# New slots for the state space layer between the expert steps of a two-layer network

### What does this kernel compute?

```python
x = L0_attn_x
x = _layernorm(x + attention(x, 16 heads of 128, causal))
x = _layernorm(x + moe0(x))         # 32 experts of width 96, top 6, and a shared one of 192
x = _layernorm(x + ssm(x))          # below
x = _layernorm(x + moe1(x))         # 16 experts of width 176, top 4 in 2 of 4 groups, and a shared one of 352

def ssm(x):
    gate, hBC, dt = jnp.split(x @ in_proj_w.T, [E, E + CONV_DIM], axis=-1)
    h, Bm, Cm = split(_silu(causal_conv4(hBC) + conv_b))
    dt = jax.nn.softplus(dt + dt_bias)
    # state space scan over the sequence, 8 heads of 64, state of 64
    y = scan(h * dt, exp(A * dt), Bm, Cm) + D * h
    yf = y * jax.nn.silu(gate)
    yn = norm_w * (yf * jax.lax.rsqrt(jnp.mean(yf * yf, -1) + EPS))
    return yn @ out_proj_w.T
```

### What was edited?

A pair has 34 slots instead of 32, and its last slot is 58 instead of 54. The steps of a slot move against each other, the two heads of a bank stand in neighbouring slots (16, 17, 20, 21, ... instead of 15, 17, 19, ...), and four mix buffers are used instead of three. The first norm of every pair turns both halves in one slot into two banks (it did so for pair 0 only; for the others it turned them one after the other through one bank, two slots apart). One pause tick before the routed blocks is left out, the scattering of quad 1 starts at tick 100 instead of 104, and MARKS is laid anew. Before the change the first block is tick 114, after it 113.

```diff
-PAUSES = 2
+PAUSES = 1
-SCATTERED = {0: [78 + v for v in range(QUAD_ROWS)], 1: [B0 - 10 + v // 2 for v in range(QUAD_ROWS)]}
+SCATTERED = {0: [78 + v for v in range(QUAD_ROWS)], 1: [100 + 5 * v // 8 for v in range(QUAD_ROWS)]}
-PAIR_SLOTS = 32
-END = 54
+PAIR_SLOTS = 34
+NORM, END = -6, 58
-MARKS = (-6, 28), (0, 33), (23, 54), (82, 103), (95, B0), (142, K0), (FRONT[-1] + END, K0 + 8)
+MARKS = (NORM, 28), (0, 33), (28, 54), (34, 58), (62, 80), (68, 84), (96, 106), (102, 110), (104, B0), (152, K0), (FRONT[-1] + END, K0 + 7)
-def norm_slot(p, c):
-    return -6 + 2 * c if p else -3
-def norm_slots(p):
-    return range(norm_slot(p, 0) - 3, norm_slot(p, 0))
-        IN_RING, DECAY_RING, MIXES = 3, 2, 3
+        IN_RING, DECAY_RING, MIXES = 3, 2, 4
@@ norm_banks
-            if n == 1 and q == 0:
+            if n == 1:
                 return A_BANK, B_BANK
@@ scalar: high parts of the norms, gate scores
-                    for c in range(DC):
-                        if o == norm_slot(p, c) + 1:
+                    if o == NORM + 4:
+                        for c in range(DC):
                             ln_high(1, p, c)
-                        if o == 40 + 2 * c:
+                        if o == 42 + 2 * c:
                             ln_high(2, p, c)
...
@@ vector
-                        if o == 35 + b:
+                        if o == 36 + b:
                             out_add(p, b)
-                    if o == 34:
+                    if o == 35:
                         out_scales(p)
-                    if o == 36:
+                    if o == 37:
                         ln_stats(p, out_added, QUAD * (p + 1))
-                    if o == 37:
+                    if o == 38:
                         ln_root(p)
-                    if o == 38:
+                    if o == 39:
                         ln_rows(2, p)
-                        if o == 40 + 2 * c:
+                        if o == 42 + 2 * c:
                             ln_low(2, p, c)
-                    if o == 46:
+                    if o == 48:
                         gate_read(L1, p)
-                    if o == 48:
+                    if o == 50:
                         gate_choose(L1, p)
-                    if o == 50:
+                    if o == 53:
                         if p in ROUTED_QUADS:
                             rows_placed(p)
...
-                    if o == norm_slots(p)[2]:
+                    if o == NORM + 2:
                         ln_rows(1, p)
-                        if o == norm_slot(p, c) + 1:
+                    if o == NORM + 4:
+                        for c in range(DC):
                             ln_low(1, p, c)
@@ tensor
-                    for c in range(DC):
-                        if o == norm_slot(p, c):
-                            if p == 0:
-                                pe.wait_ge(o_added, LAST_OUT)
-                            elif c:
-                                pe.wait_ge(lnT_lo[1], DC * p + 1)
-                            elif p == 1:
-                                pe.wait_ge(logit_read, QUADS)
-                            elif p == 2:
-                                pe.wait_ge(rank_read, 1)
-                            else:
-                                pe.wait_ge(rows_known, 1)
+                    if o == NORM + 3:
+                        if p:
+                            pe.wait_ge(silu_gate_ready, EJ * p)
+                        else:
+                            pe.wait_ge(o_added, LAST_OUT)
+                        for c in range(DC):
                             ln_turn(1, p, c)
                     if o == 0:
-                        if p:
-                            pe.wait_ge(silu_gate_ready, EJ * p)
                         pe.wait_ge(lnT_lo[1], DC * (p + 1))
                         project(p, JOB_DT)
-                        if o == 15 + 2 * hd:
+                        if o == 16 + 2 * hd - hd % 2:
                             products(p, hd)
-                    if o == 33:
+                    if o == 34:
                         squares(p)
-                        if p < PAIRS - 1:
-                            pe.wait_ge(lnT_lo[1], DC * (p + 2))
+                        if p == 0:
+                            pe.wait_ge(logit_read, QUADS)
+                        elif p == 1:
+                            pe.wait_ge(rank_read, 1)
+                        elif p == 2:
+                            pe.wait_ge(rows_known, 1)
                         else:
                             pe.wait_ge(combT_copied, turn_no(L1, p))
                         project_out(p, 0)
-                    if o == 35:
+                    if o == 36:
                         project_out(p, 1)
-                        if o == 39 + 2 * c:
+                        if o == 41 + 2 * c:
                             if c:
                                 pe.wait_ge(lnT_lo[2], DC * p + 1)
                             ln_turn(2, p, c)
-                    if o == 49:
+                    if o == 52:
                         pe.wait_ge(logit_read, QUADS + p + 1)
                         if p in ROUTED_QUADS:
                             rank(p)
                         else:
                             gate_turn(L1, p)
...
```

More of the change, by code:

```diff
@@ L227 @@
         SLOTS_AT.setdefault(_i, []).append((_p, _g - _front))
-def norm_slot(p, c):
-    return -6 + 2 * c if p else -3
-def norm_slots(p):
-    return range(norm_slot(p, 0) - 3, norm_slot(p, 0))
 def slots_at(i):
-    return [(p, o) for p, o in SLOTS_AT.get(i, ()) if norm_slots(p)[0] <= o < END]
+    return [(p, o) for p, o in SLOTS_AT.get(i, ()) if NORM <= o < END]
 def program(nc, x_rows, x_cols, attn_w, l0_gate, l1_gate, w_all, l1_w, ssm_cols, out_w, out):
@@ L749, in _ @@
                             decay_load(p, hd)
-                    if o == 51 and p not in ROUTED_QUADS:
+                    if o == 54 and p not in ROUTED_QUADS:
                         comb_store(L1, p)
@@ L1148, in _ @@
                     for c in range(DC):
-                        if o == 40 + 2 * c:
+                        if o == 42 + 2 * c:
                             ln_high(2, p, c)
-                    if o == 44:
+                    if o == 46:
                         gate_logits_copy(L1, p)
-                    if o == 47:
+                    if o == 49:
                         gate_score(L1, p)
@@ L1623, in _ @@
                     if p == ROUTED_QUADS[-1]:
-                        if o == 51:
+                        if o == 54:
                             table()
-                        if o == 53:
+                        if o == 56:
                             rows_read()
@@ L1648, in _ @@
                             taps(p, k)
-                    if o == norm_slots(p)[0]:
+                    if o == NORM:
                         ln_stats(p, y_added, 2 * (p + 1))
-                    if o == norm_slots(p)[1]:
+                    if o == NORM + 1:
                         ln_root(p)
-                    if o == norm_slots(p)[2]:
+                    if o == NORM + 2:
                         ln_rows(1, p)
-                    for c in range(DC):
-                        if o == norm_slot(p, c) + 1:
+                    if o == NORM + 4:
+                        for c in range(DC):
                             ln_low(1, p, c)
@@ L2072, in _ @@
                             ln_turn(2, p, c)
-                    if o == 43:
+                    if o == 45:
                         gate_logits(L1, p)
-                    if o == 45:
+                    if o == 47:
                         gate_logits_turn(L1, p)
-                    if o == 49:
+                    if o == 52:
                         pe.wait_ge(logit_read, QUADS + p + 1)
@@ L2082, in _ @@
                             gate_turn(L1, p)
-                    if o == 49 and p == ROUTED_QUADS[-1]:
+                    if o == 52 and p == ROUTED_QUADS[-1]:
                         count()
-                    if o == 52 and p == ROUTED_QUADS[-1]:
+                    if o == 55 and p == ROUTED_QUADS[-1]:
                         rows_turn()
```

### Where does the old version spend its time?

How to read it: one execution, slowest core, us unless ns; L and a number is a source line. 1 busy time by engine, 2 the same in 40 slices (tenths; PEclk the granted TensorE clock), 3 DMA queues, 4 the chain that set the end, 5 groups by cost and what they waited for, 6 DMA issues and landing times.

```text
span 1656.3 us, 29805 instructions
## 1 busy us (share of the span) xinstructions
PE 1569.7 (95%) x9861; PEld 1378.1 (83%) x9861; DVE 1105.7 (67%) x2931; ACT 741.1 (45%) x1901; POOL 545.6 (33%) x366
## 2 busy tenths in 40 slices
PE   7999999999999979999999999999979999999997
PEld 5988888898888868888887888787768989788886
DVE  5878878787877775556557669655764653477533
ACT  5666656666665543434322433243325433322221
POOL 2322223232322004323355236633640120276242
PEclk9999999999999999999999999999999999999999
DMA  8455446545453016666675567555656886677663
GB/s 291 159 216 182 177 153 221 198 172 215 168 190 140 1 53 210 191 196 195 199 227 160 168 193 229 163 159 173 197 191 192 265 268 221 218 232 235 222 193 105
DMA packets 126120, 312.10 MB, mean 188 GB/s; under 512 B 15190, under 2 KB 35454, under 8 KB 124990
## 3 DMA queue, kind: packets, MB, share of 16 engines
q1 hardware_dynamic: 122941, 302.35, 55.4%
q0 software_dynamic: 3072, 8.39, 1.5%
HBM read 231.22 MB, written 78.94 MB: 187 GB/s over the span
## 4 chain that ended last, share of the span: by engine, by line
PE 49%; issue 21%; DVE 13%; POOL 10%; ACT 4%; DMA 1%; SPq 1%; DVEq 0%; POOLq 0%; another core or an unknown queue 0%; ACTq 0%
PE psum L507 43%; POOL act_sb L831 7%; POOL mix L849 2%; PE psum L1719 2%; DVE s_sb L1310 1%; PE psum L1730 1%; ACT p_sb L964 1%; POOL xs L861 1%; PE psum L1709 1%; ACT kT_hi L923 1%; PE psum L1924 1%; DVE s_sb L1308 1%; DVE kT_lo L1192 1%; DVE pT_lo L1325 1%; DVE x L1338 1%
## 5 line engine op out<-in xcount | busy, mean ns | idle before, releaser
L507 PE MATMUL psum<-xT_hi,gu_w 128*128 128x512 f32 x1264 | 433.9, 404 | 4.6 <-DVE act_sb L1450 4.2
L831 POOL TENSOR_TENSOR act_sb<-act_sb,comb 128x512 f32<-128x512 f32 x140 | 232.9, 1664 | 496.2 <-DVE act_sb L1450 495.2
L1005 ACT ACTIVATE gated<-psum 128x512 f32<-128x512 f32 (+1 forms) x160 | 95.7, 598 | 499.8 <-PE psum L507 494.1
L1450 DVE TENSOR_TENSOR act_sb<-psum,gated 128x512 f32<-128x512 f32 (+1 forms) x160 | 110.4, 690 | 292.8 <-PE psum L507 269.8
L507 PEld LDWEIGHTS psum<-xT_hi,gu_w 128*128 128x128 f32 x1264 | 240.7, 190 | 63.3 <-issue 5.7
L507 PE MATMUL psum<-xT_lo,gu_w 128*128 128x512 f32 x632 | 252.1, 399 | 0.0
L787 POOL TENSOR_TENSOR split_stage<-raw_stage,split_stage 128x768 fp32r<-128x768 f32 x56 | 103.0, 1839 | 352.3 <-ACT split_stage L913 352.3
L507 PEld LDWEIGHTS psum<-d_w,act_hi 128*128 128x128 f32 x1280 | 173.7, 188 | 15.7 <-issue 2.1
L507 PE MATMUL psum<-d_w,act_hi 128*128 128x256 f32 x1280 | 179.0, 282 | 0.4 <-ACT act_hi L1013 0.4
L507 PEld LDWEIGHTS psum<-xT_lo,gu_w 128*128 128x128 f32 x632 | 120.3, 190 | 22.6
L962 ACT ACTIVATE p_sb<-s_sb,neg_max 128x128 f32<-128x128 f32 x128 | 51.6, 403 | 171.8 <-DVE neg_max L1310 171.8
(11 more groups left out here) (252 smaller groups left out, 3813.8 us busy)
## 6 DMA issues: line engine op xcount, KB each, us to landing
gu_w<-w_split SPq DMA_DIRECT2D x160, 512.0 KB
w_split<-split_stage SPq DMA_DIRECT2D x56, 768.0 KB, 4.0
d_w<-w_split SPq DMA_DIRECT2D x160, 256.0 KB
bw<-l_w SPq DMA_DIRECT2D x47, 480.0 KB
raw_stage<-w_all SPq DMA_DIRECT2D x56, 384.0 KB, 4.5
xs<-zeros SPq DMA_DIRECT2D x14, 1536.0 KB, 7.8
decay_all<-decay_dram SPq DMA_DIRECT2D x32, 384.0 KB, 5.4
in_w<-w_split SPq DMA_DIRECT2D x40, 256.0 KB, 4.1
```

Source lines behind the costliest of these rows:

```text
L507: last = nc.tensor.matmul(out_ap, w, m, start=start and n == 0, stop=stop and n == len(pairs) - 1, **kw)
L831: pool.tensor_tensor(act_sb[:, s % 2, :], act_sb[:, s % 2, :], comb[:, comb_block(s) % 2, :], ALU.mult).then_inc(comb_done, 1)
L1005: act.activation(gated[to, s % 2, :], psum[0:to.stop - to.start, G_BANK, :], ACT.Silu).then_inc(gated_ready, 1)
L1450: dve.tensor_tensor(act_sb[r, s % 2, :], psum[r, G_BANK if packed(s) else U_BANK, :], gated[r, s % 2, :], ALU.mult).then_inc(t_ready, 1)
```

### How fast was the old version?

| what | value |
|---|---|
| median time of the kernel, 3 runs | 1657.74 us |
| time of the profiled execution | 1658.34 us |
| its span | 1656.3 us |
| mean granted TensorE clock | 0.984 |
| TensorE matmul busy | 1569.7 us, 95% |
| VectorE busy | 1105.7 us, 67% |
| ScalarE busy | 741.1 us, 45% |
| GpSimd busy | 545.6 us, 33% |

### Did it help?

New time over old: 0.9962, so close to no change.

The kernel became faster, but by little: 1650.61 us (median of 13 runs, 1644.88 to 1653.64) against 1656.81 us (13 runs of the kernel before, 1654.51 to 1659.84). The ratio is 0.9962, with a 95% interval of 0.9952 to 0.9973. The forecast was 1638 us.

The account below looks back on a forecast made before the run. The prediction took TensorE, busy for 95% of the span, to bound the kernel. It summed 1657.7 - 19.7 - 8 + 7 to near 1637 us and forecast 1638 us, with a range from 1620 to 1655 us.

Parts of the forecast that it names:

- 7 us on new waits: Around each norm, six slots fall in four ticks, with both banks turned and split before the projections: 7 us added.
- 19.7 us: TensorE's waits for the second norm's turn, y, the squares, combine weights and routed rows: together 19.7 us to go.
- 6.5 us for the routed rows: Before the routed blocks: second scatter starts four ticks earlier, ends three ticks before the rows load; 6.5 us to go.
- 6.7 us before the first norm's turns: At the first norm's turns: one slot stays behind its rows, so 6.7 us of waits stay.
- the way to a slower kernel: VectorE falls behind in dense ticks, some 4 us more at eight places, about 1668 us; slower given chance 0.11.
- second norm's wait of 4.1 us: At the second norm's turn: one slot more behind its rows, so the single 4.1 us wait goes.
- 4.6 us for y: At the heads' products: a bank's two stand together, three slots before the next bank's, so 4.6 us go.
- squares' 2.5 us: At the squares: one slot more behind square_sum, so 2.5 us of waits go.
- combine weights' 2.0 us: At the combine weights: one slot more, so 2.0 us of waits go.
- Eight us come back from the clock: In stretches granted 0.83 or 0.88 of full speed beside idle time: some dips go, estimated 8 us.

### Why the gain was a third of the forecast

The forecast was 1638 us, a gain of 20 us; the measured one is 6.2 us, from 1656.81 to 1650.61 us. The main cause is one slot boundary. The prediction saw that slots would stand more densely and put 7 us on new waits; that term was mis-sized. The waits that are new or grew, without the one for the routed rows, came to 16.4 us, of which 12.9 us are for the convolution taps. The new map puts slots 4 and 5 of pairs 0, 1 and 2 into one tick each, and the projection of slot 5 needs the bank that VectorE reads for the taps in slot 4. In pairs 1 and 2 VectorE first has the inverse root of the previous pair's second norm there. TensorE's waits for these taps rose from 2.6 us to 15.5 us, two of them 5.4 us long, with stretches granted 0.83 and 0.91 of full speed around them. With slot 5 of those three pairs put one tick later, and nothing else altered, the kernel took 1633.93 us: the waits for the taps were 4.6 us and the stretches were granted 1.00. So the boundary cost 16.7 us. In the profiled spans it is 16.5 us: 10.2 us without a matmul (the waits for the taps alone are less by 10.9 us) and 6.3 us for the same 9861 matmuls, at a mean clock of 0.992 instead of 0.988. With the tick still shared, and the taps only moved ahead of the norm on VectorE, the kernel took 1639.36 us and the two long waits were 1.4 us each. So the long waits needed both: a shared tick, and the inverse root ahead of the taps. Either one taken away brings them down to 1.2 to 1.4 us, though the stretch holds the same work. (In pair 0, with a shared tick and no root, the wait was 2.5 us.)

All waits of TensorE from 640 us on went from 34.8 to 32.5 us. The forecast took 19.7 us away, and 20.1 us did go, but that the two agree is luck: the forecast's sum holds 6.5 us for the routed rows that did not go, and leaves out 6.7 us before the first norm's turns that did. What the forecast named as the way to a slower kernel happened in part: VectorE was late in the dense ticks, only not for the turns of the first norm and the products, at eight places, but for the projections, at three.

Point by point:

- *The second norm's wait of 4.1 us goes, with a slot more between its rows and its turn.* It did. It was still 4.0 us with the first norm alone moved in the kernel before. By the old map rows and turn of pair 1, where the wait was, shared tick 93; by the new one they lie in ticks 87 and 89. That this did it fits, but it was not tried by itself.
- *Pairing the two heads of a bank takes the 4.6 us for y, the scan's output that VectorE reads from the bank.* The row went, but mostly by other parts of the layout. With the heads two slots apart again, in the otherwise changed kernel, only 1.5 us came back and the time was 1650.64 us, that is, the same. Both in the kernel before and in that one the reading and the next bank's product share a tick at 2 of 12 places, and only those two are waited at (1.1 and 3.5 us, 0.8 and 0.6 us). Why these last are the shorter ones was not isolated.
- *The squares' 2.5 us and the combine weights' 2.0 us go, with a slot more each.* The first went (its two slots shared tick 88 in pair 1 before, and lie in ticks 82 and 84 after), of the second 1.3 us stayed.
- *The earlier scatters take the 6.5 us for the rows of the first routed blocks.* This step failed: the wait rose to 7.9 us, although the last scatter was issued 10 us earlier (1215.8 instead of 1225.8 us). The loads went out 1.9 us earlier (1232.1 instead of 1234.0 us), but TensorE had run out of other work 3.4 us earlier (1229.9 instead of 1233.3 us). The rows' loads stand in SyncE's queue behind the last down matmul and six weight loads. With the rows put ahead of the weights the wait was 1.8 us, one of 2.6 us for weights came, and the kernel took 1643.89 us.
- *The first norm's 6.7 us stay, since one slot still lies between its rows and its turn.* This failed too, on the good side: none was left. Before, a decay scan of 2.9 us ran on VectorE right ahead of pair 1's rows; now the norm stands behind the last scan. With the norm alone moved so in the kernel before, 3.4 of the 6.7 us went and the time fell to 1645.05 us, more than the whole change brought. Of pair 1's wait of 2.9 us, though, 2.5 us stayed there without the scan: in that kernel its rows and its turn share tick 58, and after the whole change they lie in ticks 55 and 56. Distance in slots did not tell the wait; the ticks between, and what VectorE had to do in them, fit it.
- *Eight us come back from the clock.* In the profiles the same 9861 matmuls took 4.8 us less. The mechanism held: the dips went where the waits went (the stretch from 1040 us on from 0.83 to 1.00), but new waits brought their own.

The stretch around the first wait of 5.4 us was granted 0.83, and with slot 5 one tick later and that wait at 1.2 us it was granted 1.00. This agrees with the Trainium skill, page "TensorE: Matmul & The Clock Gate", section "What's actually happening", by which the array is throttled by default and activity releases the throttle.

### What carries over to other kernels?

Where slots are mapped onto ticks, look at the pairs of slots that now fall into one tick, and for each at the operand or the bank that the second takes from the first: engines run in order, so a step of another pair that stands ahead of it on the slower engine is in the wait. Of the waits for VectorE and GpSimd above 2.4 us named here, all but one (pair 1's first norm in the kernel before) stood at such a shared tick. A distance of one slot says little until one has added up, from the timeline, what the producing engine runs in it. And before a wait for a DMA is put down to the data's producer, read the issuing queue: what stands ahead of the load there, and what its landing shares the DMA engines with.

### What did the runs show of the hardware?

- The loads of xb (128 KB each) landed in 2.1 us (median from issue) when issued ahead of six weight loads (three of 480 KB, three of 88 KB), and in 5.1 us behind them. The landing of a small load was longer by 3.0 us with the large ones issued just before it. This fits the Trainium skill, page "DMA: Bandwidth & Descriptors", section "Issuing engines are not separate DMA queues", by which the DMAs that ScalarE, SyncE or GpSimd start run on the same 16 DMA engines and interleave.
- A wait of one length does not always bring a dip. With the first norm alone moved, a wait of 2.5 us before pair 1's turn stood in a stretch granted 1.00, and one of 2.5 us before the squares in one granted 0.91:

```profile
895.00:915.00 20.00, 17.48 (x101) 14.70 (x100) 14.90 (x27) 5.96 (x11) 8.73 (x6) 1.00 0.51 152
1070.00:1090.00 20.00, 17.55 (x98) 15.48 (x97) 8.16 (x11) 4.04 (x8) 7.19 (x6) 0.91 0.53 169
```
- Where waits were taken away, the same matmuls took less time too, by 0.4 to 1.0 us for each us less without a matmul: 6.3 us beside 10.2 us with slots 4 and 5 apart, 6.6 beside 7.2 us with the first norm alone moved, 5.0 beside 4.8 us with the taps ahead of the norm, and 2.1 beside 4.9 us with the rows loaded ahead of the weights. It is no fixed rate: the change itself, which moved waits about, took 4.8 us from the matmuls beside 2.2 us.
